# A two-stage sequence kernel: ScalarE's queue issues the early row loads and the last pairs' copies, the last channel is stored in halves, and GpSimd's half tables become copies of 64 partitions

## The chip, the core and the metric

The kernel runs on one core of a Trainium2 chip. The metric is device time in microseconds (us). Engines are named as the profile names them: PE is TensorE's matmuls, PEld its weight loads, DVE is VectorE, ACT is ScalarE, POOL is GpSimd, SP is SyncE, whose queue issues nearly all DMAs here.

## What is computed

The input `x` has 128 batches of 64 channels and 1024 times. Two residual layers follow one another: a small MLP over the channels, with weights chosen by each batch's session, and a long convolution over time whose kernel `K` comes from a sum over 64 complex modes of each channel.

```python
W = W_sess[session_ids]
b = b_sess[session_ids]
h = jnp.einsum('bct,bch->bht', xm, W) + b[:, :, None]
h = jax.nn.gelu(h, approximate=False)
out = jnp.einsum('bht,hs->bst', h, W2) + b2[None, :, None]
...
K = _get_kernel(log_dt, C, log_A_real, A_imag, Lq)
y = jnp.fft.irfft(jnp.fft.rfft(u, n=n) * jnp.fft.rfft(K, n=n)[None], n=n)[..., :Lq]
y = y + u * D[:, None]
...
x = x + _L0_cond_ref(x, itok_B_0_7, _lenS, itok_B_2182_4065, ...)
x = x + _L1_cond_ref(x, L1_cond_log_dt, ..., itok_B_78_3631)
```

Here `xm` is `x` with the channels at and above the batch's count set to zero; both layers' results are masked by a length of the batch. The second layer mixes over time within one channel, so it needs a channel of all batches, while the first layer needs all channels of a batch.

## The kernel before

**Stage 1** runs over 64 pairs of batches (`PAIRS`), with two batches of 64 channels on the 128 partitions. A pair `p` lies in slot `p % 12` of `xt` (`XS` = 12). ScalarE, or VectorE for odd pairs from 40 on, makes the upper fp16 half of the scaled input, VectorE the lower half (`split_hi`, `split_lo`, two pairs ahead); TensorE multiplies (`hidden`, lines 1088 and 1090); ScalarE applies Gelu to the two batches (line 741); TensorE multiplies by `W2` (`output`, line 1100), one pair behind; VectorE adds bias and input in place (`add_mlp`, line 917), which counts `x1_ready` up. TensorE works from products of pair `p` to the output of pair `p - 1`; the products of `p` wait for the first Gelu of `p - 1`, because one pair of PSUM banks is shared.

SP's queue is written out by hand in `stage1`. For each pair it waits for `x1_ready`, stores the pair channel by channel into the DRAM scratch `x1_dram` (`store_x1`, line 327, two DMAs, semaphore `x1_stored[p % 12]`), waits for the stores of pair `p - 2` and loads `x` of pair `p + 10` (line 322), and copies the second weights of a later pair (line 342). Between these stand the steps of the convolution's kernel: after pair 41 it carries the kernel rows through DRAM (`turn_kernel`, lines 389 and 391), at pair 50 it stores the two fp16 halves of the kernel rows (`store_kernel`, lines 398 and 399, four small DMAs, after VectorE's `split_kernel` at pair 48), and at pairs 52 to 55 it loads the first four Toeplitz tables (line 404).

**The hand-over.** Stage 2 needs `xt[:, XO + h, :]` to hold channel `h` of all 128 batches, two rows to a pair. For channels 0 and 1 (`EARLY` = 2) this is put together from six DMAs on the semaphore `c_loaded[h]`: rows 0 to 112 (pairs 0 to 55) and rows 112 to 120 (pairs 56 to 59) come back from `x1_dram` (`load_rows`, line 409), and the rows of pairs 60 to 63 are copied inside SBUF straight from those pairs' slots (`copy_rows`, line 413). A load of rows may only be issued when the pairs in it have been stored. Channels 2 to 4 come in two loads (0 to 112, 112 to 128), channels 5 to 7 whole.

**Stage 2** runs over the 64 channels, eight to a step (`step2`). TensorE transposes the channel's blocks (`turn`, line 1142, waits for `c_loaded`), multiplies by chunk tables (lines 1167, 1172, 1190) and adds what the state carries over (`carried`, line 1199, three matmuls for each of the chunks 1 to 3); the last chunk counts `conv_done`. ScalarE scales both halves of the result (`unscale`, line 791), the first after `conv_done`; VectorE writes them over the channel backwards under the length mask (`finish`, line 978, first half first); SP stores the channel (line 443).

**GpSimd** makes the tables of the convolution during stage 1, in quarters (`in_quarters`). Three tables hold one function on partitions 0 to 63 and another on 64 to 127 (`by_halves` and the lines after it): the first multiplied by a column that is 1 on the upper partitions, the second by its opposite into `outer`, then the sum of both. After the tables it waits for the kernel rows, makes `k_hi` (line 498) and then the first two channels' tables (`gen`, lines 493 and 494).

## Time and profile before

| what | value |
|---|---|
| median of 3 runs | 606.2 us (605.8 to 607.82) |
| the profiled execution | 607.42 us |
| its span | 605.6 us |
| mean granted clock in the span | 0.986 |
| PE busy | 576.2 us (95%) |
| DVE, ACT, POOL busy | 448.7, 401.7, 445.1 us |
| DMA | 145.93 MB, mean 241 GB/s |

The span runs from the first instruction to the last; the profiled execution's own time has 1.8 us around it. Times in the rows below are counted from the span's start. Stage 1 ends at about 243 us. "Busy" says little for PE, whose matmuls overlap; what bounds a stretch is seen from waits and from the chain that ended last.

### The profile page before, as it was taken

What the parts mean: (1) busy time and instruction counts of PE and PEld (TensorE: products, weight loads), DVE (VectorE), ACT (ScalarE), POOL (GpSimd) and SP (SyncE); (2) the same over time, 40 slices, a digit from 0 to 9 for tenths busy, and PEclk for the clock granted to TensorE, in tenths of its full rate; (3) what the DMA queues carried; (4) which work ended last, traced back from release to release, by engine and by line L of the source; (5) the groups of instructions that cost most, each with busy time, mean ns of one, the idle gap of its engine ahead of it and who ended that gap; (6) DMA issues with size and microseconds to landing.
All of it is one profiled execution on the core that took longest, in us unless ns stands there. A gap on an engine that the chain in (4) does not pass through costs nothing.

```text
span 605.6 us, 16926 instructions
## 1 busy us (share of the span) xinstructions
PE 576.2 (95%) x5744; PEld 405.7 (67%) x5744; DVE 448.7 (74%) x809; ACT 401.7 (66%) x703; POOL 445.1 (73%) x550
## 2 busy tenths in 40 slices
PE   6987999999998999499999999999999999999996
PEld 4222333232422322499999999999999999999995
DVE  5685988889699897367777777777777777777774
ACT  3998999999676886255665556655566555665553
POOL 3828999999999200268887888878888788887880
PEclk9997999999999999699999999999999999999999
DMA  6996999999979989747877788877777787777743
GB/s 186 358 306 199 305 307 313 312 323 316 307 220 335 288 268 312 197 161 209 235 229 206 216 215 228 229 206 211 217 229 225 209 208 220 231 226 207 220 108 141
DMA packets 63442, 145.93 MB, mean 241 GB/s; under 512 B 9371, under 2 KB 30630, under 8 KB 63398
## 3 DMA queue, kind: packets, MB, share of 16 engines
q1 hardware_dynamic: 62854, 145.10, 79.2%
q8 instruction: 25, 0.41, 0.3%
q10 hardware_dynamic: 544, 0.27, 0.2%
q14 instruction: 19, 0.16, 0.1%
HBM read 75.90 MB, written 67.27 MB: 236 GB/s over the span
## 4 chain that ended last, share of the span: by engine, by line
PE 88%; ACT 4%; DVE 3%; issue 2%; SPq 1%; DMA 1%; ACTq 0%; DVEq 0%
PE psum L1190 21%; PE psum L1100 15%; PE psum L1088 14%; PE psum L1167 11%; PE psum L1199 10%; PE psum L1142 9%; PE psum L1172 4%; PE psum L1149 2%; ACT hid L741 2%; ACT xs L727 1%; DVE xs L907 1%; DMA ws_raw<-in_L_cond_W_sess_dram 1%; SPq L413 1%; PE psum L1109 1%; DVE xs L898 0%
## 5 line engine op out<-in xcount | busy, mean ns | idle before, releaser
L1190 PE MATMUL psum<-toep,xs 128*128 128x256 f16 (+1 forms) x1536 | 158.9, 247 | 0.0
L741 ACT ACTIVATE hid<-psum,bias_all 128x1024 f32<-128x1024 f32 x128 | 135.7, 1111 | 33.3 <-PE psum L1090 29.9
L785 ACT ACTIVATE state<-psum 128x128 f16<-128x128 f32 x192 | 53.2, 277 | 144.7 <-PE psum L1167 128.8
L1190 PEld LDWEIGHTS psum<-toep,xs 128*128 128x128 f16 x1536 | 131.9, 98 | 10.5
L947 DVE SCALAR_TENSOR_TENSOR xs<-psum,xs 128x512 f16<-128x512 f32 x128 | 88.5, 692 | 52.3 <-ACT xs L774 52.3
L1100 PE MATMUL psum<-hid,w_sb 128*64 128x512 f32 x512 | 124.6, 607 | 1.6 <-ACT k_raw L732 1.1
L907 DVE SCALAR_TENSOR_TENSOR xs<-xt,channel_scale,xs 128x1024 f16<-128x1024 f32 x64 | 93.8, 1465 | 32.0 <-ACT xs L727 31.4
L1088 PE MATMUL psum<-xs,w_tab 64*128 64x512 f16 x384 | 97.6, 389 | 10.5 <-ACT hid L741 7.0
L493 POOL TENSOR_TENSOR gen<-far_u,near_c 128x512 f32 (+2 forms) x66 | 69.5, 1053 | 48.9 <-issue 43.9
L917 DVE SCALAR_TENSOR_TENSOR xt<-psum,b_col,xt 128x512 f32<-128x512 f32 x128 | 90.8, 741 | 9.3 <-PE psum L1100 8.3
L1090 PE MATMUL psum<-xs,w_second 64*128 64x512 f16 x384 | 97.6, 389 | 0.0
L1167 PE MATMUL psum<-xs,in_tab 128*128 128x128 f16 x1152 | 96.3, 220 | 1.0 <-DVE xs L947 0.7
L1088 PEld LDWEIGHTS psum<-xs,w_tab 64*128 x384 | 31.8, 96 | 94.8 <-issue 66.3
L978 DVE COPY_PREDICATED xt<-iota_t,psum 128x512 f32<-128x512 int32 x128 | 93.8, 734 | 1.5 <-ACT psum L791 1.5
L968 DVE SCALAR_TENSOR_TENSOR state<-psum,state 128x128 f16<-128x128 f32 x192 | 54.6, 285 | 52.8 <-ACT state L785 52.8
L494 POOL TENSOR_TENSOR gen<-gen,gen_t 128x512 f32<-128x512 f32 (+1 forms) x66 | 83.0, 1259 | 5.0
L1142 PE MATMUL psum<-ident,xt 128*128 128x128 f32 x512 | 78.9, 278 | 6.1 <-DMA xt<-xt 6.1
L493 POOL TENSOR_TENSOR turn_tab<-turn_hl,ident 128x256 f16<-128x256 f16 x64 | 40.2, 628 | 59.3 <-PE psum L1199 59.3
L774 ACT ACTIVATE xs<-psum 128x512 f16<-128x512 f32 x128 | 75.6, 590 | 8.4 <-PE psum L1142 8.4
L1167 PEld LDWEIGHTS psum<-xs,in_tab 128*128 128x128 f16 x1152 | 75.5, 98 | 3.0 <-issue 1.6
L791 ACT ACTIVATE psum<-psum 128x512 f32<-128x512 f32 x128 | 75.7, 592 | 1.7 <-PE psum L1199 1.7
L1100 PEld LDWEIGHTS psum<-hid,w_sb 128*64 128x64 f32 x512 | 31.3, 137 | 66.6 <-issue 63.8
(154 smaller groups left out, 769.2 us busy)
## 6 DMA issues: line engine op xcount, KB each, us to landing
xt<-in_x_dram SPq DMA_DIRECT2D x64, 512.0 KB, 5.7
x_scratch<-xt SPq DMA_DIRECT2D x128, 256.0 KB, 4.3
out_dram<-xt SPq DMA_DIRECT2D x64, 512.0 KB, 3.0
xt<-x_scratch SPq DMA_DIRECT2D x59, 512.0 KB, 5.2
toep<-k_halves SPq DMA_DIRECT2D x64, 128.0 KB, 5.7
xt<-x_scratch SPq DMA_DIRECT2D x5, 448.0 KB, 5.7
w_second<-w_tab SPq DMA_DIRECT2D x64, 32.0 KB, 4.9
ws_raw<-in_L_cond_W_sess_dram ACTq DMA_DIRECT2D x1, 256.0 KB, 4.0
```

The source lines that it names most:

```text
L493: mul = lambda o, a, b: nc.gpsimd.tensor_tensor(o, a, b, ALU.mult)
L741: nc.scalar.activation(hid[:, p % 2, j, :], flat(hid_banks(p, j)), ACT.Gelu, bias=bias_all[:, 2 * p + j:2 * p + j + 1], scale=UNSCALE).the ...
L907: V.scalar_tensor_tensor(out=xs[:, p % NS, 1, :], in0=xt[:, p % XS, :], scalar=channel_scale[:, p:p + 1], in1=xs[:, p % NS, 0, :], op0=ALU ...
L917: V.scalar_tensor_tensor(out=xt[:, s, cols], in0=mlp_banks[:, half, :], scalar=b2_col[:, 0:1], in1=xt[:, s, cols], op0=ALU.add, op1=ALU.ad ...
L947: V.scalar_tensor_tensor(out=u_lo[:, s % 2, blocks, :].rearrange("p k b -> p (k b)"), in0=turn_bank(q), scalar=SCALE, in1=u_hi[:, s % 2, b ...
L978: V.copy_predicated(xt[:, XO + s % NX, cols], mask[:, cols].bitcast(I32), backwards).then_inc(out_ready, 1)
L1088: M(hid_banks(p, 0)[:, bank, :], w_flat[:, bass.ds(at + weight * HID, HID)], xs[0:H, p % NS, half, cols], start=n == 0, stop=n == 2)
L1090: ins = M(hid_banks(p, 1)[:, bank, :], w_second[H:P, p % NX, weight, :], xs[H:P, p % NS, half, cols], start=n == 0, stop=n == 2)
L1100: ins = M(mlp_banks[j * H:(j + 1) * H, bank, :], w2_sb[:], hid[:, p % 2, j, bank * HALF:(bank + 1) * HALF], start=True, stop=True)
L1142: ins = nc.tensor.transpose(turn_bank(q)[:, b * P:(b + 1) * P], xt[:, XO + s, k * P:(k + 1) * P], ident[:])
L1167: ins = M(state_bank(c), in_tab[:, s % 2, table, b, :], u_halves[half][:, s % 2, PER * c + b, :], start=b == 0 and n == 0, stop=c == 0 and ...
L1190: M(y[:, 0:CHUNK - b * P], u_halves[u][:, s % 2, PER * c + b, :], toep[:, s % NT, half, b * P:CHUNK], start=c % 2 == 0 and b == 0 and n == ...
```

## The change

Five things change.

- The loads of rows 0 to 112 of channels 0, 1 and 2 are issued by ScalarE's queue instead of SP's: channel 0 after the activations of pair 59, behind a wait until pairs 52 to 55 are stored; channels 1 and 2 after those of pairs 61 and 62.
- The copies of pairs 62 and 63 are issued by ScalarE's queue after stage 1, each pair when VectorE has finished it; those of pairs 60 and 61 stay on SP's, now each ahead of its own pair's stores.
- VectorE splits the kernel rows at pair 46 instead of 48, SP stores the halves at pair 46 instead of 50, and loads the Toeplitz tables at pairs 49 to 52 instead of 52 to 55.
- The three half tables of GpSimd are each made by two scaled copies of 64 partitions, in quarters, without the sum.
- `conv_done` is counted twice a channel, after chunk 1 and after chunk 3, ScalarE waits for each half by itself, and SP stores the last channel in two halves of 512 times.

```diff
-        SPLIT_PAIR = 48
+        SPLIT_PAIR = 46
...
+        def load_rows(queue, h, begin, end):
+
+            queue.dma_start(xt[begin:end, XO + h, :], x1_dram[h, begin:end, :]).then_inc(c_loaded[h], 16)
...
                     sp.wait_ge(x1_ready, 2 * p + 2)
-                    if p >= PAIRS - 2:
+                    if PAIRS - 4 <= p < PAIRS - 2:
                         for h in range(EARLY):
                             copy_rows(h, p)
                     store_x1(p)
...
-                    if p == SPLIT_PAIR + 2:
+                    if p == SPLIT_PAIR:
                         store_kernel()
-                    if PAIRS - NX - NT <= p < PAIRS - NX:
-                        if p == PAIRS - NX - NT:
+                    if SPLIT_PAIR + 3 <= p < SPLIT_PAIR + 3 + NT:
+                        if p == SPLIT_PAIR + 3:
                             sp.wait_ge(s_kstored, 64)
-                        load_toeplitz(p - (PAIRS - NX - NT), p - (PAIRS - NX - NT))
-                    if p == PAIRS - 6:
-                        for n in range(PAIRS - XS, PAIRS - NX):
-                            sp.wait_ge(*stored(n))
-                    if p >= PAIRS - 6 and p - (PAIRS - 6) < EARLY + 1:
-                        load_rows(p - (PAIRS - 6), 0, 2 * (PAIRS - NX))
-                    if p == PAIRS - 3:
-                        for n in (PAIRS - 4, PAIRS - 3):
-                            for h in range(EARLY):
-                                copy_rows(h, n)
+                        load_toeplitz(p - SPLIT_PAIR - 3, p - SPLIT_PAIR - 3)
...
-                    sp.wait_ge(out_ready, 2 * h + 2)
-                    store_out(h, s)
+                    if last and s == NX - 1:
+                        for half in range(2):
+                            sp.wait_ge(out_ready, 2 * h + 1 + half)
+                            cols = slice(half * HALF, (half + 1) * HALF)
+                            sp.dma_start(out[:, h, cols], xt[:, XO + s, cols]).then_inc(out_stored[s], 16)
+                    else:
+                        sp.wait_ge(out_ready, 2 * h + 2)
+                        store_out(h, s)
...
-            only_top = lambda o, a: scaled(o, a, is_top[:, 0:1])
-            only_bottom = lambda o, a: scaled(o, a, is_bottom[:, 0:1])
-
-            def by_halves(dst, top, bottom):
-
-                in_quarters(only_top, dst, top)
-                link(in_quarters(only_bottom, outer[:], bottom))
-                link(in_quarters(add, dst, dst, outer[:]))
+            def by_halves(dst, top, bottom, sign):
+
+                link(in_quarters(lambda o, a: scaled(o, a, 1.0), dst[0:N], top[0:N]))
+                link(in_quarters(lambda o, a: scaled(o, a, sign), dst[N:P], bottom[N:P]))
...
-            by_halves(far_u[:, :, 1, :], far_c[:], far_s[:])
-            in_quarters(only_bottom, far_v[:, :, 1, :], far_c[:])
-            link(in_quarters(only_top, outer[:], far_s[:]))
-            link(in_quarters(sub, far_v[:, :, 1, :], far_v[:, :, 1, :], outer[:]))
+            by_halves(far_u[:, :, 1, :], far_c[:], far_s[:], 1.0)
+            link(in_quarters(lambda o, a: scaled(o, a, -1.0), far_v[0:N, :, 1, :], far_s[0:N]))
+            link(in_quarters(lambda o, a: scaled(o, a, 1.0), far_v[N:P, :, 1, :], far_c[N:P]))
...
+                    if p == PAIRS - 5:
+                        for n in range(PAIRS - XS, PAIRS - NX):
+                            act.wait_ge(*stored(n))
+                        load_rows(act, 0, 0, 2 * (PAIRS - NX))
+                    if PAIRS - 4 < p < PAIRS - 4 + EARLY + 1:
+                        load_rows(act, p - (PAIRS - 4), 0, 2 * (PAIRS - NX))
+
+            def copy_last_rows():
+
+                for p in (PAIRS - 2, PAIRS - 1):
+                    act.wait_ge(x1_ready, 2 * p + 2)
+                    for h in range(EARLY):
+                        act.dma_start(xt[2 * p:2 * p + 2, XO + h, :], xt[h:H + h + 1:H, p % XS, :]).then_inc(c_loaded[h], 16)
...
             def unscale(h, s, half):
-                if half == 1:
-                    act.wait_ge(conv_done, h + 1)
+                act.wait_ge(conv_done, 2 * h + 2 - half)
...
-                if c == CHUNKS - 1:
+                if c % 2 == 1:
                     ins.then_inc(conv_done, 1)
```

SP's queue at the end of stage 1, from pair 61's stores on (`x1_ready` is VectorE's count, `x_scratch` the DRAM scratch, `xt<-xt` a copy of one pair's two rows), before:

```order
L327 DMA x_scratch<-xt 64x1024 [waits x1_ready]
L327 DMA x_scratch<-xt 64x1024
L413 DMA xt<-xt 2x1024 x4
L413 DMA xt<-xt 2x1024 [waits x1_ready]
L413 DMA xt<-xt 2x1024
L327 DMA x_scratch<-xt 64x1024 x2
L409 DMA xt<-x_scratch 8x1024 [waits x1_stored10,x1_stored11,x1_stored9,x1_stored8]
L409 DMA xt<-x_scratch 8x1024
L413 DMA xt<-xt 2x1024 [waits x1_ready]
L413 DMA xt<-xt 2x1024
L327 DMA x_scratch<-xt 64x1024 x2
```

and of the change, from pair 61's copies on:

```order
L404 DMA xt<-xt 2x1024 [waits x1_ready]
L404 DMA xt<-xt 2x1024
L331 DMA x_scratch<-xt 64x1024 x2
L331 DMA x_scratch<-xt 64x1024 [waits x1_ready]
L331 DMA x_scratch<-xt 64x1024
L317 DMA xt<-x_scratch 8x1024 [waits x1_stored10,x1_stored11,x1_stored9,x1_stored8]
L317 DMA xt<-x_scratch 8x1024
L331 DMA x_scratch<-xt 64x1024 [waits x1_ready]
L331 DMA x_scratch<-xt 64x1024
```

The four copies of pairs 62 and 63 have left SP's queue, and those of pairs 60 and 61 no longer stand together behind pair 61's stores.

ScalarE's program from pair 59's activations to the splitting of pair 62, before:

```order
L741 ACTIVATE hid<-psum,bias_all 128x1024 [waits h_ready,o_ready]
L741 ACTIVATE hid<-psum,bias_all 128x1024
L741 ACTIVATE hid<-psum,bias_all 128x1024 [waits h_ready,o_ready]
L741 ACTIVATE hid<-psum,bias_all 128x1024
L727 ACTIVATE xs<-xt,channel_scale 128x1024 [waits x_loaded2,h_ready]
```

and of the change:

```order
L733 ACTIVATE hid<-psum,bias_all 128x1024 [waits h_ready,o_ready]
L733 ACTIVATE hid<-psum,bias_all 128x1024
L317 DMA xt<-x_scratch 112x1024 [waits x1_stored6,x1_stored7,x1_stored5,x1_stored4]
L733 ACTIVATE hid<-psum,bias_all 128x1024 [waits h_ready,o_ready]
L733 ACTIVATE hid<-psum,bias_all 128x1024
L719 ACTIVATE xs<-xt,channel_scale 128x1024 [waits x_loaded2,h_ready]
```

A DMA with a wait for four pairs' stores now stands between pair 59's activations and pair 60's.

ScalarE's program from pair 62's activations to the first table of stage 2, before:

```order
L741 ACTIVATE hid<-psum,bias_all 128x1024 [waits h_ready,o_ready]
L741 ACTIVATE hid<-psum,bias_all 128x1024
L741 ACTIVATE hid<-psum,bias_all 128x1024 [waits h_ready,o_ready]
L741 ACTIVATE hid<-psum,bias_all 128x1024
L780 ACTIVATE in_tab<-psum 128x256 [waits gen_turned]
```

and of the change:

```order
L733 ACTIVATE hid<-psum,bias_all 128x1024 [waits h_ready,o_ready]
L733 ACTIVATE hid<-psum,bias_all 128x1024
L317 DMA xt<-x_scratch 112x1024
L733 ACTIVATE hid<-psum,bias_all 128x1024 [waits h_ready,o_ready]
L733 ACTIVATE hid<-psum,bias_all 128x1024
L752 DMA xt<-xt 2x1024 [waits x1_ready]
L752 DMA xt<-xt 2x1024
L752 DMA xt<-xt 2x1024 [waits x1_ready]
L752 DMA xt<-xt 2x1024
L786 ACTIVATE in_tab<-psum 128x256 [waits gen_turned]
```

The load for channel 2 and the four copies have come in; the first table of stage 2 stands behind them.

## Rows read from the trace of the kernel before

**Rows 1.** The page's part 2: granted clock in 40 slices of 15.1 us, in tenths.

```profile
PEclk9997999999999999699999999999999999999999
```

**Rows 2.** Chain that ended last, around the hand-over: start us, us, what.

```profile
243.66 0.47 SPq L413
...
244.69 0.51 SPq L327
...
246.00 0.48 SPq L409
...
247.51 2.02 DMA xt<-xt
```

**Rows 3.** Timeline of the hand-over: start us, us, engine line, form, count [idle before <-releaser].

```profile
238.95 1.61 DVE L917 SCALAR_TENSOR_TENSOR xt<-psum,b_col,xt 128x512 f32<-128x512 f32 x2 [1.61 <-PE psum L1100]
...
241.35 1.61 DVE L917 SCALAR_TENSOR_TENSOR xt<-psum,b_col,xt 128x512 f32<-128x512 f32 x2 [0.79 <-PE psum L1100]
...
249.57 1.97 PE L1142 MATMUL psum<-ident,xt 128*128 128x128 f32 x8 [6.11 <-DMA xt<-xt]
...
252.28 0.80 PE L1167 MATMUL psum<-xs,in_tab 128*128 128x128 f16 x6 [0.75 <-DVE xs L947]
...
260.24 0.50 PE L1167 MATMUL psum<-xs,in_tab 128*128 128x128 f16 x6
...
265.65 0.50 PE L1167 MATMUL psum<-xs,in_tab 128*128 128x128 f16 x6
```

**Rows 4.** Windows: us, busy of five engines (instructions), PEclk, DMA share, GB/s.

```profile
240.00:243.50 3.50, 2.38 (x10) 0.69 (x10) 2.13 (x4) 0.18 (x2) 0.00 (x0) 1.00 0.99 365
...
247.00:249.50 2.50, 0.00 (x0) 0.00 (x0) 0.00 (x0) 0.00 (x0) 1.29 (x2) 0.57 0.40 138
...
48.90:52.80 3.90, 3.88 (x16) 1.29 (x18) 1.28 (x1) 2.80 (x3) 3.65 (x6) 0.50 0.39 139
```

**Rows 5.** SP's timeline at pair 55's stores; landing of the stores of pairs 53 to 55.

```profile
224.21 1.32 SPq L327 DMA_DIRECT2D x_scratch<-xt  x2
...
DMA to landing us min/median/max: 4.9/5.5/5.8
```

**Rows 6.** Timeline of ScalarE and TensorE: pair 60's activations, pair 61's first product.

```profile
228.25 2.12 ACT L741 ACTIVATE hid<-psum,bias_all 128x1024 f32<-128x1024 f32 x2 [1.15 <-PE psum L1090]
...
229.89 0.39 PE L1088 MATMUL psum<-xs,w_tab 64*128 64x512 f16 x1
```

**Rows 7.** Timelines: GpSimd, SP's kernel rows, VectorE's pair 45, TensorE's stall; one landing.

```profile
160.01 1.83 POOL L498 TENSOR_SCALAR far_u<-far_c,is_top 128x256 f32<-128x256 f32 x4
...
169.03 2.80 POOL L498 TENSOR_SCALAR far_v<-far_c,is_bottom 128x256 f32<-128x256 f32 x4
...
184.11 1.01 POOL L496 TENSOR_SCALAR d_col<-d_col 64x1 f32<-64x1 f32 x1
...
185.48 0.40 POOL L498 TENSOR_SCALAR k_hi<-k_rows 64x256 f16<-64x256 f32 x1
...
177.11 0.47 SPq L391 DMA_DIRECT2D k_rows<-k_bounce  x1
...
k_rows<-k_bounce SPq DMA_DIRECT2D x1, 64.0 KB, 2.1
...
181.57 1.40 DVE L917 SCALAR_TENSOR_TENSOR xt<-psum,b_col,xt 128x512 f32<-128x512 f32 x2
...
190.64 0.38 PE L1088 MATMUL psum<-xs,w_tab 64*128 64x512 f16 x1 [1.99 <-DVE xs L907]
```

**Rows 8.** The end: three rows of the chain, and the page's DMA issues (median landing).

```profile
599.42 1.00 PE psum L1199 x9
...
600.44 0.59 ACT psum L791
...
601.79 0.71 DVE xt L978
...
out_dram<-xt SPq DMA_DIRECT2D x64, 512.0 KB, 3.0
```

More of the change, by code:

```diff
@@ L405, in load_toeplitz @@
                              ).then_inc(t_loaded[slot % NT], 16)
-            def load_rows(h, begin, end):
-                sp.dma_start(xt[begin:end, XO + h, :], x1_dram[h, begin:end, :]).then_inc(c_loaded[h], 16)
             def copy_rows(h, p):
```

15 lines of the change are left out of this document (8 added, 7 removed).

## The prediction

> **What bounds the kernel now.** I read the page first. TensorE is busy in nearly every slice, and the row of granted clocks [rows 1] shows where it is not at full speed: one slice near 45 us and one that begins at 242 us, where the first stage (64 pairs of batches through the MLP) hands over to the second (64 channels through the convolution). Then the windowed chain [rows 2], the timeline [rows 3] and the windows [rows 4] of that hand-over. VectorE finishes pair 62 at 238.95 + 1.61 = 240.56 us and pair 63 at 241.35 + 1.61 = 242.96 us; channel 0 is transposed only at 249.57 us, after TensorE idled 6.11 us on a copy `xt<-xt` [rows 3]. From pair 63 to that transpose 6.6 us pass, of which the awaited copy itself takes 2.02 us [rows 2]; the rest is SP's queue, which must first get through the remaining copies of pairs 60 to 62, pair 62's stores at 244.69 us and two 8-row loads from 246.00 us [rows 2]. The DMA engines were meanwhile 0.40 busy, and the granted clock fell to 0.57 in that window [rows 4]. Elsewhere each channel costs 260.24 to 265.65 = 5.41 us of TensorE work [rows 3], which the change leaves alone. So three places count: the hand-over, what the moved issues do to ScalarE in pairs 59 to 63, and the tail.
>
> **The hand-over (the gain).** Channel 0 needs six DMAs: rows 0 to 112, rows 112 to 120, and the copies of pairs 60 to 63. After the change SP copies pairs 60 and 61 as they come (two issues of about 0.5 us [rows 2], inside a pair's time). Pair 62's stores go out at 240.56 us and the 8-row loads right behind them, near 241.8 us instead of 246.00 us. ScalarE issues pair 63's copy at 243.0 us instead of 247.51 us. A copy alone took 2.02 us [rows 2]; the loads stand behind stores, and a store under load took 4.9 to 5.8 us to land [rows 5]. So channel 0 is complete between 242.96 + 2.0 and 241.8 + 5.8 = 247.6, that is 2.0 to 4.6 us after pair 63. I take 2.3 us, near the copy's own row, since the engines now have only pair 62's stores ahead: 6.6 - 2.3 = 4.3 us gained, bounds 2.0 to 4.6.
>
> The Trainium skill ("DMA: Bandwidth & Descriptors", section "Issuing engines are not separate DMA queues") speaks against this: transfers from several issuing engines run on the same 16 DMA engines, and a second issuer saves only issuing time, usually small beside the transfer. By that little but issuing time would be saved, which is rival E's 604.6 us below.
>
> Late next: channel 2. Its last 16 rows can be read only once pair 63's stores have landed, and they come behind two 448 KB loads. In this trace they landed before TensorE came to them; I keep that distance from pair 63.
>
> The clock is the second half of it. It fell during the 6.1 us gap and stayed at the lower level (1.2 GHz) through the first channel: from its first state matmuls at 252.28 us to the next channel's at 260.24 us are 7.96 us, against 5.41 us at 2.4 GHz [rows 3]. A gap of 2.3 us may or may not make it fall: TensorE was idle 1.99 us at 190.64 us without a fall [rows 7], and 6.1 us with one. If it stays up, up to 7.96 - 5.41 = 2.5 us more come back, of which channel 2's rows leave some 1.8 us. The likeliest case leaves this out, because TensorE also has next to nothing to do between its last output, which ends before VectorE's 242.96 us, and channel 0.
>
> **ScalarE in pairs 59 to 63 (a cost).** ScalarE's queue now waits, after pair 59's activations, until pairs 52 to 55 are stored. SP runs behind there: pair 55's stores were issued at 224.21 to 225.53 us and stores of that stretch landed 4.9 to 5.8 us after issue, 5.5 in the median [rows 5], so at about 230.5 us; ScalarE wants pair 60 at 228.25 us [rows 6]. Before the change SP waited for this itself, where nobody was behind it. The change also moves SP's own work. The four small stores of the kernel's halves go ahead of pair 47 instead of 51, which is neutral by pair 55; four Toeplitz loads rather than three precede it, one issue more (some 0.65 us, half of what the two stores took [rows 5]). Against that SP waited for VectorE after the stall at 190.64 us [rows 7], and no Toeplitz load stands between the stores of pairs 52 to 55 any more, so the engines have less queued. I choose 1.3 us for the first and a landing of 4.5 to 5 us for the second, which puts the landing at 228.3 us (227.5 to 231). One issue of 0.5 to 0.9 us follows; pair 60 starts at about 229.1 us, 0.85 us late. Its first activation would have ended near 229.3 us and TensorE's next products started at 229.89 us [rows 6], so about half of that is slack and the first stage ends 0.4 us later; bounds 0 and 2.4 us (landing at 230.5). Loads for channels 1 and 2 and the last copies are issued while TensorE sets the pace (ScalarE idled 1.15 us ahead of pair 60 [rows 6]), at no cost.
>
> **GpSimd and the kernel's halves (nothing, with a cover).** One half table took 160.01 to 169.03 = 9.0 us [rows 7], in 12 instructions of 128 partitions; three such tables go to 8 copies of 64 partitions each. The nearest row is `k_hi<-k_rows`, 64 x 256 in 0.40 us [rows 7]: 8 x 0.40 = 3.2 us a table, some 17 us saved; at the 0.7 us of the slowest old quarter it would still be 10. Nobody waits: GpSimd then only reaches the kernel rows before they arrive. They were issued at 177.11 us and took 2.1 us [rows 7], so from 179.2 us it needs 1.01 + 0.2 + 0.40 and two links, and `k_hi` is ready at 181.1 us instead of 185.88. VectorE now splits at pair 46 instead of 48, reached at 181.57 + 1.40 = 182.97 us: 1.9 us of cover. With GpSimd at its old pace VectorE, and TensorE behind it, would wait 2.9 us. The 1.99 us stall at 190.64 us came from a VectorE split that ran while GpSimd made its first tables; these now come 4.8 us earlier, so I expect the stall to go. That is worth nothing at the end, since ScalarE then waits for pair 55's store from an earlier moment; it lengthens TensorE's gap before pair 61's products from 0.4 to about 2.4 us.
>
> **The tail (a gain).** Channel 63's last nine matmuls take 1.00 us and both halves wait for all [rows 8]. Now the first half is released after three, 0.67 us sooner. ScalarE's second pass still starts at 600.44 us, so VectorE's last copy ends at 600.44 + 0.59 + 0.1 + 0.71 = 601.85 instead of 602.50 us: 0.65. The last store is half as big: a 512 KB store landed in 3.0 us [rows 8], a copy of 8 KB in 2.02 [rows 2], so half of the difference, 0.5, is the most; I take 0.35. Sum 1.0 us, bounds 0.6 and 1.2.
>
> The steady channels gain nothing: ScalarE's half now waits for its own release, but in its queue it stands behind a state that TensorE makes after the whole channel before.
>
> **Sum.** The profiled execution took 607.42 us; 607.42 - 4.3 + 0.4 - 1.0 = 602.5. It lies 1.2 us above the median of the runs shown, 606.2, so on that scale 601.3 us.
>
> **Rivals.**
> A (chance 0.38): as above, clock down once at the hand-over, **601.3 us**.
> B (0.22): the clock stays up there; 1.8 us more, 599.5 us. For it: a gap of 2.3 instead of 6.1 us.
> C (0.22): the clock also falls in the new gap before pair 61. The price is in the fall at 46 us: 3.9 us of work at 0.50 [rows 4], nearly half of it lost, 1.9 us: 603.2 us. For it: the gap adds up to about 2.4 us; against it: 1.99 us passed without a fall [rows 7].
> D (0.12): ScalarE's new wait eats the gain. With pair 55's store landing at 230.5 us, as before, the first stage ends 2.4 us later, with C's clock 4.3 us: 4.3 + 1.0 - 4.3 leaves 1.0, about 605.2 us, no change (0.07 of it). From a landing at 231.5 us on it is slower than before, one for one; past 233.3 us by over 1.8 us, say 609 us (0.05). For it: the queue's landing times of 4.9 to 5.8 us [rows 5] leave SP no margin. Against it: a landing at 233 us would take a delay of SP that no part of the change makes.
> E (0.06): the copies land no sooner because the engines are full; they were 0.99 busy from 240 to 243.5 us [rows 4]. Then only the issue of two copies, 1.0 us, is saved in place of 4.3: 606.2 - 1.0 + 0.4 - 1.0 = 604.6 us.
>
> **Numbers.** 0.3%, or 1.8 us, is about what a measurement can tell from no change. A, B and C are faster by more: 0.82. E and the first part of D are within it, 0.13; the rest of D is slower, 0.05. The range takes in A to C with half a us to one us about each: 598.8 to 604.8 us.
>
> **What would show it.** Right: TensorE's wait for `xt<-xt` falls from 6.1 to about 2 us; ScalarE's queue waits for x_scratch after pair 59, with TensorE idle 1 to 3 us before pair 61's products; `k_lo` runs without VectorE waiting; the last copy of VectorE ends 3.1 us or less before the end. Wrong: a TensorE wait over 4 us near pair 61 (D), or a wait for `x_scratch` at channel 0 or 2 in place of the copy (E); a VectorE wait for `k_hi` would break the cover.

## The result, and the profile after

The changed kernel took 604.34 us (median of 10 runs, 602.67 to 606.26), the kernel before 607.24 us in the same measurement (10 runs, 603.68 to 608.41): a ratio of 0.9955, 95% interval 0.9933 to 0.9977. The forecast gain was 4.9 us; measured are 2.9 us, 1.4 to 4.1 us by the interval. The forecast of 601.3 us lies below the fastest run; the median is just inside the end of its range at 604.8 us.

The profiled execution (606.26 us, span 604.5 us) shows where the gain went. From the timelines of both kernels, stage by stage:

| stretch | before, us | after, us | difference | forecast |
|---|---|---|---|---|
| start to pair 0 ready | 21.34 | 22.39 | +1.05 | 0 |
| pair 0 to pair 55 ready | 196.39 | 195.94 | -0.45 | 0 |
| pair 55 to pair 63 ready | 25.24 | 28.32 | **+3.08** | +0.4 |
| pair 63 to channel 1's state matmuls | 17.28 | 12.79 | **-4.49** | -4.3 |
| from there to the end | 345.38 | 345.04 | **-0.34** | -1.0 |

The first line is no effect of the change: pair 0 was ready between 20.0 and 22.6 us in the profiled executions shown below, whatever the kernel. Without it the lines sum to -2.2 us, near the 2.9 us that the medians differ by.

The hand-over shrank nearly as forecast. The page's clock row, then the timeline (columns as in [rows 3]):

```profile
PEclk9997999999999999799999999999999999999999
```

```profile
245.04 1.61 DVE L922 SCALAR_TENSOR_TENSOR xt<-psum,b_col,xt 128x512 f32<-128x512 f32 x2 [0.79 <-PE psum L1105]
...
249.39 1.97 PE L1147 MATMUL psum<-ident,xt 128*128 128x128 f32 x8 [2.25 <-DMA xt<-xt]
...
259.43 0.50 PE L1172 MATMUL psum<-xs,in_tab 128*128 128x128 f16 x6
...
264.84 0.50 PE L1172 MATMUL psum<-xs,in_tab 128*128 128x128 f16 x6
```

The transposes begin 249.39 - (245.04 + 1.61) = 2.74 us after pair 63 where it was 6.61 us [rows 3], and TensorE's wait for `xt<-xt` fell from 6.11 to 2.25 us. From channel 1 on a channel takes 5.41 us as before. Windows (columns as in [rows 4]) show the clock still falling to the lower level there, behind that shorter gap; the last line is that of the kernel before:

```profile
246.60:249.40 2.80, 0.45 (x3) 0.21 (x3) 0.86 (x4) 0.38 (x1) 0.24 (x1) 0.99 0.69 202
249.30:256.20 6.90, 6.06 (x37) 5.43 (x38) 3.21 (x6) 2.41 (x6) 3.23 (x3) 0.51 1.03 243
...
247.40:257.60 10.20, 7.28 (x43) 6.42 (x44) 3.74 (x7) 3.06 (x7) 0.96 (x1) 0.50 0.84 208
```

Of the 4.49 us in the table 3.87 are the shorter distance. The other 0.62 us lie in channel 0 itself, 10.04 us from the first transposes to channel 1's state matmuls instead of 10.67: the lower clock ended near 256.2 us instead of 257.6 us.

What was not forecast at this size stands in pairs 58 to 61, in the timelines of TensorE and ScalarE:

```profile
222.05 0.38 PE L1093 MATMUL psum<-xs,w_tab 64*128 64x512 f16 x1 [1.30 <-DMA w_second<-w_tab]
...
229.39 0.38 PE L1093 MATMUL psum<-xs,w_tab 64*128 64x512 f16 x1 [0.74 <-DMA w_second<-w_tab]
...
231.62 0.36 ACTq L317 DMA_DIRECT2D xt<-x_scratch  x1
...
232.14 2.12 ACT L733 ACTIVATE hid<-psum,bias_all 128x1024 f32<-128x1024 f32 x2 [3.07 <-PE psum L1105]
...
233.49 0.38 PE L1093 MATMUL psum<-xs,w_tab 64*128 64x512 f16 x1 [0.76 <-ACT hid L733]
```

ScalarE's 3.07 us are put down to TensorE, which had long been done: the row of ScalarE's own queue shows that its load of channel 0 went out only at 231.62 us, 0.09 us after pair 55's second store landed (issued at 226.77 us, 4.8 us to landing). Pair 60's activations thus begin at 232.14 instead of 228.25 us [rows 6]. And TensorE twice waits for the second weights, which SP copies: a wait that the kernel before did not have. Both come from SP's queue; its timeline from the kernel rows on, and the landing of pair 55's two stores:

```profile
174.01 0.59 SPq L384 DMA_DIRECT2D k_bounce<-k_raw  x1
178.85 0.48 SPq L386 DMA_DIRECT2D k_rows<-k_bounce  x1
179.37 1.24 SPq L331 DMA_DIRECT2D x_scratch<-xt  x2
...
226.11 1.45 SPq L331 DMA_DIRECT2D x_scratch<-xt  x2
...
DMA to landing us min/median/max: 3.9/4.3/4.8
```

SP waits 4.25 us between the two DMAs that turn the kernel rows (174.60 to 178.85 us), and from there to pair 55's stores at 226.11 us it issues one DMA after the other with hardly a gap, 5.8 us behind VectorE at pair 42 and 7.8 us at pair 55. In the kernel before the two distances are 4.8 and 6.5 us.

The tail: VectorE and SP, and the landing of the last stores, after; the last line is that of the kernel before for the same place.

```profile
599.70 1.38 DVE L983 COPY_PREDICATED xt<-iota_t,psum 128x512 f32<-128x512 int32 x2 [0.80 <-ACT psum L796]
600.45 0.99 SPq L443 DMA_DIRECT2D out_dram<-xt  x2
...
DMA to landing us min/median/max: 2.5/2.7/2.9
```

```profile
DMA to landing us min/median/max: 2.6/2.6/2.6
```

GpSimd's copies of 64 partitions took 1.5 to 2.9 us for four, and it now waits for the kernel rows:

```profile
156.36 2.94 POOL L495 TENSOR_SCALAR far_u<-far_c 64x256 f32<-64x256 f32 x4
159.38 1.52 POOL L495 TENSOR_SCALAR far_u<-far_s 64x256 f32<-64x256 f32 x4
...
181.06 1.12 POOL L493 TENSOR_SCALAR d_col<-d_col 64x1 f32<-64x1 f32 x1 [11.21 <-DMA k_rows<-k_bounce]
...
182.54 0.40 POOL L495 TENSOR_SCALAR k_hi<-k_rows 64x256 f16<-64x256 f32 x1
...
183.37 2.19 DVE L895 SCALAR_TENSOR_TENSOR k_lo<-k_rows,k_hi 64x256 f16<-64x256 f32 x1
```

### The profile page after: what moved, and what is told of

Read it like the earlier page. It is cut to its first block, busy times and chain, and to the rows that moved or that the text cites. A ratio compares the mean times of both kernels' runs of the same rounds, so it can differ in the third digit from the quotient of the medians.

```text
span 604.5 us, 16995 instructions
## 1 busy us (share of the span) xinstructions
PE 577.1 (95%) x5744; PEld 405.4 (67%) x5744; DVE 444.9 (74%) x809; ACT 401.7 (66%) x703; POOL 430.0 (71%) x538
## 4 chain that ended last, share of the span: by engine, by line
PE 76%; ACT 9%; DVE 4%; issue 4%; DMA 4%; SPq 1%; ACTq 0%; DVEq 0%
PE psum L1195 21%; PE psum L1172 11%; PE psum L1204 10%; PE psum L1147 9%; PE psum L1105 9%; PE psum L1093 9%; ACT hid L733 5%; PE psum L1177 4%; ACT xs L719 3%; PE psum L1154 2%; DMA w_second<-w_tab 2%; DVE xs L912 2%; DVE xt L922 1%; DMA x_scratch<-xt 1%; DMA ws_raw<-in_L_cond_W_sess_dram 1%
## 5 line engine op out<-in xcount | busy, mean ns | idle before, releaser
L1105 PE MATMUL psum<-hid,w_sb 128*64 128x512 f32 x512 | 126.2, 614 | 1.6 <-ACT k_raw L724 1.1
L912 DVE SCALAR_TENSOR_TENSOR xs<-xt,channel_scale,xs 128x1024 f16<-128x1024 f32 x64 | 89.8, 1403 | 34.8 <-ACT xs L719 34.2
L1093 PE MATMUL psum<-xs,w_tab 64*128 64x512 f16 x384 | 97.6, 390 | 12.8 <-ACT hid L733 7.7
```

The lines of the kernel that those rows point to most:

```text
L912: V.scalar_tensor_tensor(out=xs[:, p % NS, 1, :], in0=xt[:, p % XS, :], scalar=channel_scale[:, p:p + 1], in1=xs[:, p % NS, 0, :], op0=ALU ...
L1093: M(hid_banks(p, 0)[:, bank, :], w_flat[:, bass.ds(at + weight * HID, HID)], xs[0:H, p % NS, half, cols], start=n == 0, stop=n == 2)
L1105: ins = M(mlp_banks[j * H:(j + 1) * H, bank, :], w2_sb[:], hid[:, p % 2, j, bank * HALF:(bank + 1) * HALF], start=True, stop=True)
```

## The experiments

Each kernel was timed against the kernel before (ratios; six to twelve runs each, one run for `whole`) and profiled once. The four columns on the right come from that one profiled execution: how far SP's stores of pair 42 stand behind VectorE, when pair 55's stores had landed, how long it is from pair 55 to pair 63, and from pair 63 to the first transpose.

| kernel | ratio to before, 95% interval | SP behind at 42 | 55 ready to landed | 55 to 63 ready | 63 to transposes |
|---|---|---|---|---|---|
| before | 1 | 4.8 | 12.8 | 25.2 | 6.6 |
| after | 0.9955, 0.9933 to 0.9977 | 5.8 | 13.2 | 28.3 | 2.7 |
| act60 | 0.9948, 0.9924 to 0.9972 | 7.1 | 15.9 | 29.9 | 2.3 |
| wfirst | 1.0009, 0.9987 to 1.0032 | 6.4 | 14.1 | 30.8 | 2.6 |
| both | 0.9986, 0.9965 to 1.0008 | 6.2 | 14.8 | 26.6 | 4.3 |
| split48 | 0.9983, 0.9958 to 1.0008 | 5.3 | 15.3 | 32.0 | 2.6 |
| turn_act | 0.9884, 0.9856 to 0.9911 | 0.8 | 12.1 | 27.2 | 2.7 |
| toep_act | 0.9951, 0.9927 to 0.9975 | 5.7 | 12.7 | 27.8 | 2.8 |
| turn_toep | 0.9905, 0.9876 to 0.9933 | 0.5 | 10.8 | 25.9 | 3.0 |
| copies | 0.9972, 0.9948 to 0.9996 | 5.5 | 14.1 | 25.2 | 7.5 |
| turn60 | 0.9894, 0.9860 to 0.9929 | 0.5 | 10.9 | 25.2 | 3.8 |
| rows | 1.0020, 0.9994 to 1.0046 | 5.1 | 12.0 | 27.1 | 4.2 |
| turn_copies | 0.9924, 0.9896 to 0.9952 | 0.3 | 11.4 | 25.2 | 3.1 |
| whole | (one run, 600.63 us) | 0.6 | 10.3 | 25.4 | 3.0 |
| hole | 0.9940, 0.9913 to 0.9966 | 3.3 | 12.9 | 28.0 | 3.2 |
| half | 0.9908, 0.9878 to 0.9939 | 4.1 | 7.8 | 25.2 | 2.8 |
| tiny | 1.0049, 1.0019 to 1.0079 | 5.0 | 18.1 | 33.2 | 3.4 |

Two columns hold a rule. Where ScalarE waits after pair 59 and the clock stays up, pair 63 is ready 15.1 us after pair 55's stores have landed (after, `turn_act`, `toep_act`, `turn_toep`, `rows`, `whole`, `hole`, `tiny`: 15.08 to 15.13). Where nothing waits it is ready 25.2 us after pair 55 (before, `copies`, `turn60`, `turn_copies`, `half`). So the wait is free up to a landing 10.1 us after pair 55 is ready, and costs one for one beyond. In the other four something else comes in: in `act60` and `both` the load stands a pair later (`both` ends 11.7 us after the landing, `act60` waits for the weights instead), in `wfirst` and `split48` the clock fell.

**First round: four small edits of the changed kernel.** The theories were that ScalarE's wait alone made stage 1 longer (S), that SP's queue did, with the weights late too (Q), and that it was chance (N).

`act60`: channel 0's load one pair later on ScalarE's queue.

```diff
-                    if p == PAIRS - 5:
+                    if p == PAIRS - 4:
```

> ScalarE issues channel 0's load of rows 0 to 112 one pair later (after pair 60's activations instead of pair 59's); nothing else differs from the changed kernel. Theory S (ScalarE's wait for pair 55's stores made stage 1 3.7 us longer): its wait ahead of pair 60, 3.07 us in the changed kernel, falls below 1.2 us, pair 63 is ready some 3 us sooner, at 243 to 244 us, and the time is about 601.5 us. Theory Q (SP's queue fell behind; TensorE waits for second weights, 2.3 us in 3 places, and ScalarE's wait is only the rest): the wait for w_second stays near 2 us, pair 63 comes 1 to 1.5 us sooner, about 603 us. Theory N (stage 1 was just longer in that one execution): no difference, 604.3 us.

0.9948, as the changed kernel. In its profiled execution SP was further behind. The load went out at 234.78 us, 0.09 us after pair 55's stores had landed, and held up no activation; but TensorE waited for the weights 4.4 us in 4 places after 218 us, and ScalarE 2.7 us for TensorE. S fails: moving the wait gains nothing while SP is late.

`wfirst`: the second weights first in each pair on SP's queue.

```diff
                     sp.wait_ge(x1_ready, 2 * p + 2)
+                    if p >= 1 and p + NX - 1 < PAIRS:
+                        load_w(p + NX - 1, at[(p - 1) % NX])
...
                         load_x(q)
-                    if p >= 1 and p + NX - 1 < PAIRS:
-                        load_w(p + NX - 1, at[(p - 1) % NX])
```

> SP issues the copy of the second weights first in each pair, ahead of the pair's stores and of the wait for earlier stores; nothing else differs from the changed kernel. Theory Q: TensorE's wait for w_second goes from 2.3 us to 0, but ScalarE still waits for pair 55's stores, which land no sooner (231 to 232 us), so that its wait grows from 3.1 to about 5 us and the time stays within 1 us of 604.3. Theory S: the same time, with no w_second wait either; what tells them apart is whether the two waits add up (this kernel with the later load then 3 us faster than the changed one) or not. Theory N: no difference, no w_second wait to remove in most executions.

1.0009, 3.3 us slower than the changed kernel's ratio gives: a miss. The wait for the weights is gone, as Q says, and ScalarE's grew to 5.35 us. But TensorE then idled 3.71 us, and the clock fell, which no theory had in its sum:

```profile
234.65 0.38 PE L1093 MATMUL psum<-xs,w_tab 64*128 64x512 f16 x1 [3.71 <-ACT hid L733]
```

Here and in `split48` (3.46 us idle) pair 63 came 16.7 instead of 15.1 us after the landing: 1.6 us, the price of a second fall.

`both`: the two edits together.

> Both edits on the changed kernel: the second weights first in each pair, and channel 0's load on ScalarE's queue after pair 60. Theory Q: both waits are gone, pair 63 is ready at 243 us, 3.5 us sooner than in the changed kernel, and the time is 600.5 to 601.5 us. Theory S: no better than with the later load alone. Theory N: 604.3 us.

0.9986: a miss again. The profiled execution has pair 63 at 26.6 us after pair 55, but TensorE then waited 3.8 us for the later load of channel 0. Since `act60` alone stayed at 0.9948, the loss seems to come with the weights being first; no trace shows how, and the two intervals overlap.

`split48`: the kernel's halves and the Toeplitz loads at their old places.

```diff
-        SPLIT_PAIR = 46
+        SPLIT_PAIR = 48
...
-                    if p == SPLIT_PAIR:
+                    if p == SPLIT_PAIR + 2:
                         store_kernel()
...
-                    if SPLIT_PAIR + 3 <= p < SPLIT_PAIR + 3 + NT:
+                    if SPLIT_PAIR + 4 <= p < SPLIT_PAIR + 4 + NT:
```

> The kernel rows are split at pair 48, the halves stored at pair 50 and the Toeplitz tables loaded at pairs 52 to 55, as before the change; all else as in the changed kernel. Theory Q, with the moved issues as what put SP behind: the second weights land as before the change, 1.4 us or more ahead of their use, w_second is waited for under 0.3 us, pair 55's stores land 1 us sooner, and the time is 601.5 to 602.5 us. If SP fell behind for another reason (the whole of stage 1 was already 0.8 to 1.3 us later from pair 38 on), the waits stay and the time is 604.3 us, or more, since the Toeplitz loads now stand between the stores of pairs 52 to 55.

0.9983. The earlier places of the change are no burden; without them most of its gain seems gone, though the intervals overlap. ScalarE waited 6.56 us, and the window of that stretch shows the lower clock in part of it:

```profile
233.00:240.40 7.40, 5.77 (x28) 1.70 (x30) 2.77 (x4) 5.28 (x5) 0.00 (x0) 0.77 0.99 382
```

So SP's lateness stayed as the cause, but not through what the change had moved. What makes SP late was the next question.

**Second round: taking work off SP's queue.** `turn_act`: the two DMAs that turn the kernel rows go to ScalarE's queue, a pair apart.

```diff
-                    if p == K_PAIR + 2:
-                        turn_kernel()
...
+                    if p == K_PAIR + 1:
+                        act.wait_ge(s_kraw, 1)
+                        act.dma_start(k_dram.rearrange("h (a b) -> a h b", b=TB), k_raw[:]).then_inc(s_kbounce, 16)
+                    if p == K_PAIR + 3:
+                        act.wait_ge(s_kbounce, 16)
+                        act.dma_start(k_rows[:], k_dram).then_inc(s_krow, 16)
```

> On the changed kernel, the two DMAs that carry the kernel rows through DRAM are issued by ScalarE's queue, after the activations of pairs 41 and 43, instead of by SP's ahead of pair 42, where SP also waited 4.25 us between them. Theory Q2 (SP's queue works without a gap from 179 to 232 us, and its distance behind VectorE decides when the second weights and pair 55's stores land, not the place of the Toeplitz loads): SP is 1 to 2 us behind VectorE at pair 42 instead of 5.8, pair 55's stores land near 227 us, ScalarE's wait ahead of pair 60 and the waits for w_second are under 0.3 us each, pair 63 is ready at 243 us and the time is 600.5 to 601.5 us, 0.989 of the kernel before. Theory L (the stores land late because the DMA engines are slow there, not because SP issues late): pair 55's stores land after 229.5 us all the same, ScalarE waits 1 us or more, the time is 603 us or more, 0.993.

0.9884: 0.7% better than the changed kernel, the best of the study. SP is 0.8 us behind at pair 42. The windows of 170 to 180 us, the changed kernel first, show what SP's wait had cost: the DMA engines' share rises from 0.70 to 0.95.

```profile
170.00:180.00 10.00, 10.00 (x66) 3.05 (x63) 8.77 (x11) 8.37 (x8) 0.00 (x0) 1.00 0.70 193
```

```profile
170.00:180.00 10.00, 9.12 (x58) 2.77 (x56) 9.52 (x10) 7.31 (x7) 5.76 (x10) 1.00 0.95 317
```

The waits did not vanish: the weights are waited for 0.7 us in 2 places, and the stores land 12.1 us after pair 55, 2.0 us past what is free; the forecast landing of 227 us came out at 228.7. At pair 47 SP is 4.0 us behind again, with the four stores of the kernel's halves ahead of that pair's, and at pair 55 it is 6.6 us behind, where the changed kernel has 7.8. From pair 0 on the two profiled executions differ by 3.4 us: 1.25 before pair 55, 1.15 from there to pair 63, and 0.96 after it, where the lower clock lasted 3.4 us (248.4 to 251.8 us, granted clock 0.51) instead of 6.8. So what stage 1 gains by ScalarE's shorter wait is about a third of it.

`toep_act`: the four Toeplitz loads to ScalarE's queue.

```diff
-                    if SPLIT_PAIR + 3 <= p < SPLIT_PAIR + 3 + NT:
...
+                    if p in range(SPLIT_PAIR + 5, SPLIT_PAIR + 5 + 2 * NT, 2):
+                        n = (p - SPLIT_PAIR - 5) // 2
+                        act.wait_ge(s_kstored, 64)
+                        act.dma_start(toep[:, n, :, :], bass.AP(k_scratch, halves_dram[:, n:n + 1, :].offset,
...
```

> On the changed kernel, the first four Toeplitz loads are issued by ScalarE's queue after pairs 51, 53, 55 and 57, instead of by SP's at pairs 49 to 52. Theory Q2: SP saves 2.9 us of issuing ahead of pair 55's stores, which land near 228.5 us; the waits for w_second go and ScalarE's wait ahead of pair 60 falls to 0 to 1 us: 601.5 to 602.5 us, 0.991. Theory L: no change against the changed kernel, 0.9955, since the same bytes move at the same time.

0.9951, as the changed kernel: L's number. SP took 27.6 us from pair 47's stores to pair 55's with four issues fewer, 28.1 us in the changed kernel; the mean issue of a store took 0.78 instead of 0.64 us. The freed time was filled by slower issues.

`turn_toep`: both.

> Both: the kernel rows and the Toeplitz tables on ScalarE's queue. Theory Q2: nothing waits for SP any more, and the second move adds little to the first: 600 to 601.5 us, 0.988 to 0.990; more only if ScalarE's six issues, some 0.6 us each in pairs in which it idles 1.15 us, delay its activations. Theory L: as the changed kernel, 0.9955.

0.9905, within the interval of `turn_act`: the second move adds nothing.

`copies`: the last pairs' copies alone, on the kernel before.

```diff
-                    if p >= PAIRS - 2:
+                    if PAIRS - 4 <= p < PAIRS - 2:
                         for h in range(EARLY):
                             copy_rows(h, p)
...
+            copy_last_rows()
```

> The kernel before, with one part of the change: the copies of pairs 60 and 61 on SP's queue ahead of those pairs' stores, the copies of pairs 62 and 63 on ScalarE's queue. The row loads of channels 0 to 2 stay on SP's queue, and nothing else is taken over. The forecast's term for the hand-over stands if the transposes of channel 0 begin 2 to 4.6 us sooner after pair 63, and the time falls by 3 to 4.5 us: 0.993 to 0.995 of the kernel before, without any wait of ScalarE ahead of pair 60. If only the issue of two copies is saved, the gain is 1 us, 0.998.

0.9972, 1.7 us of the 3 to 4.5 expected. In the profiled execution there is nothing to see of a gain, so its cause stays open: the transposes came 7.5 us after pair 63, and now wait for the row loads, which SP issued only at 247.15 us:

```profile
247.15 1.10 SPq L405 DMA_DIRECT2D xt<-x_scratch  x2
...
250.04 1.97 PE L1145 MATMUL psum<-ident,xt 128*128 128x128 f32 x8 [7.03 <-DMA xt<-x_scratch]
```

**Third round: the parts, and a better version.** `rows`: the three row loads alone on ScalarE's queue, on the kernel before.

```diff
-                    if p >= PAIRS - 6 and p - (PAIRS - 6) < EARLY + 1:
-                        load_rows(p - (PAIRS - 6), 0, 2 * (PAIRS - NX))
...
+                    if p == PAIRS - 5:
+                        for n in range(PAIRS - XS, PAIRS - NX):
+                            act.wait_ge(*stored(n))
+                        rows_by_act(0)
```

> The kernel before, with another part of the change alone: the loads of rows 0 to 112 of channels 0 to 2 on ScalarE's queue (wait after pair 59); the copies stay where they were. Pair 55's stores land 12.8 us or more after pair 55 is ready, so stage 1 should end 15.1 us after that landing, 2.5 to 4 us later than before. SP is rid of three issues of 0.8 to 1.2 us and of one wait, so channel 0 is complete some 3 us after pair 63 instead of 6.6 if these issues were what held SP up (theory: the row loads give the gain at the hand-over); then the time is as before, 1.000. If the copies' place gives it, the distance stays near 6 us and the time is 1.004 to 1.006.

1.0020: the hand-over shrinks to 4.2 us with the copies where they were, and stage 1 is 1.9 us longer, 15.08 us after the landing. Neither part alone is worth much: SP needs both off its queue.

`turn_copies`: the copies as in `copies`, the kernel rows as in `turn_act`; row loads on SP's queue.

> The kernel before, with the copies as in the change and the kernel rows' two DMAs on ScalarE's queue; the row loads stay on SP's queue, so ScalarE waits for no store. Theory Q2: SP is 1 to 3 us behind VectorE in pairs 58 to 62 where it was 4.7 to 6.2 in the kernel with the copies alone, the transposes begin 3 us after pair 63, stage 1 ends 25.2 us after pair 55, and the time is 602 to 603 us, 0.991 to 0.993. Rival: the three row loads hold SP up by themselves, the transposes again begin 6 us or more after pair 63, and the time is 605.5 us or more, 0.997.

0.9924: as Q2 says. SP is 0.0 to 1.7 us behind in pairs 58 to 62, the transposes come 3.1 us after pair 63, and stage 1 ends 25.2 us after pair 55. Without SP's wait at pair 42 the row loads may not have had to leave its queue. One caution: this execution took 607.11 us, where nine of the twelve took 600.8 to 602.8 us. The clock was at the lower level for 3.4 us from 160.5 and from 191.2 us on, and SP stood still for 2.6 us at 188.5 us because VectorE was not ready, which helped it to be in time.

`turn60`: `turn_act` with the edit of `act60`.

> The kernel rows' two DMAs on ScalarE's queue, and channel 0's row load one pair later (after pair 60). In every kernel so far with ScalarE's wait after pair 59 and an undisturbed clock, stage 1 ended 15.1 us after pair 55's stores had landed, and in those without it 25.2 us after pair 55 was ready. Theory Q2: here the stores land some 12 us after pair 55 is ready, 1.3 us ahead of ScalarE's next look, so nothing waits: pair 63 is ready 25.3 us after pair 55, 1.9 us sooner than with the wait after pair 59, and the time is 599 to 600 us, 0.985 to 0.986. Rival: the load of channel 0, issued 3.3 us later, now lands last and TensorE waits for it at the hand-over: the time stays at 601.2 us, 0.988 or 0.989.

0.9894, the rival's number. ScalarE waits no more (25.2 us), but channel 0's load lands last, and the transposes wait for it:

```profile
243.30 1.97 PE L1144 MATMUL psum<-ident,xt 128*128 128x128 f32 x8 [3.27 <-DMA xt<-x_scratch]
```

`whole`: `turn_act`, the last channel stored in one piece.

```diff
-                    if last and s == NX - 1:
-                        for half in range(2):
-                            sp.wait_ge(out_ready, 2 * h + 1 + half)
...
```

> The kernel with the kernel rows' DMAs on ScalarE's queue, and the last channel stored whole again; its two halves of the result are still released one by one. The forecast's term for the tail takes 0.65 us from the release and 0.35 us from the smaller store. If the second is real, the end comes 0.3 us or more later after VectorE's last copy than with the halves (3.4 us there); if a half lands no sooner, it comes as soon or sooner, 3.1 to 3.4 us.

A half lands no sooner. From VectorE's last copy to the end it took 3.14 us here, 3.1 to 3.3 us in the other kernels that store the channel whole, and 3.2 to 3.7 us in those with two halves. The whole store took 2.6 us to land in `whole`, as in the kernel before; the two halves 2.5 and 2.9 us.

**Fourth round: what holds SP back.** `hole`: the wait put back into `turn_act`, without moving a DMA.

```diff
+                    if p == K_PAIR + 2:
+                        sp.wait_ge(x1_ready, 2 * p + 4)
                     sp.wait_ge(x1_ready, 2 * p + 2)
```

> The faster kernel of before (kernel rows' DMAs on ScalarE's queue), with one wait more: ahead of pair 42 SP waits until pair 43 is ready, 3.3 us in which it issues nothing; the same DMAs in the same order. Theory D (the DMA engines are nearly full in stage 1, 0.96 busy, so a hole in SP's queue is never made up, and that hole alone decides): pair 55's stores land near 13.2 us after pair 55 is ready, as in the changed kernel, instead of 12.1; ScalarE waits for them and the waits for w_second come back; 603 to 604.5 us, 0.993 to 0.9955. Theory W (the gain came from the kernel rows being ready 7 us sooner, and with them GpSimd's and VectorE's work): the time stays at 601.2 us, 0.988 to 0.990.

0.9940, inside what D gives, and its interval is apart from that of `turn_act`. Landing 12.9 us after pair 55, ScalarE waits 3.06 us, the weights are waited for 1.6 us in 2 places. So the hole alone, with no DMA moved, takes most of the gain of `turn_act` away. In the profiled executions 0.8 us of this lies between pairs 55 and 63 and 1.2 us after pair 63; how the hole acts on that last part is not shown.

`half`: fewer bytes, the same issues; the second 512 times of `x` are not loaded for pairs 50 to 63.

```diff
+                cols = slice(0, T if p < K_PAIR + 10 else HALF)
-                sp.dma_start(xt[:, p % XS, :], x[2 * p:2 * p + 2].rearrange("b c t -> (b c) t")).then_inc(x_loaded[p % XS], 16)
+                sp.dma_start(xt[:, p % XS, cols], x[2 * p:2 * p + 2].rearrange("b c t -> (b c) t")[:, cols]).then_inc(x_loaded[p % XS], 16)
```

> The changed kernel, with x of pairs 50 to 63 loaded only in its first 512 times (the second half of those pairs is what the slot held before, so their output is another): the same issues, 256 KB less for each, in all 11 us of the engines' time at the 320 GB/s of this stretch. Theory D: SP's distance behind VectorE, 5 to 8.7 us in pairs 42 to 55, falls by 3 us or more by pair 55; its stores land under 10.5 us after pair 55 is ready, no wait for w_second, ScalarE waits under 0.5 us, stage 1 ends 25.2 to 25.6 us after pair 55, 600 to 601.5 us, 0.988 to 0.990. Theory I (SP's own time for each issue sets the pace): the distances and the time of the changed kernel, 604.3 us, 0.9955.

0.9908, just above D's 0.988 to 0.990 and far from I's 0.9955. The stores land 7.8 us after pair 55, nothing waits for the weights or for those stores, and SP takes 26.2 instead of 28.1 us for pairs 47 to 55. The windows, the changed kernel first:

```profile
180.00:225.00 45.00, 41.72 (x256) 12.58 (x252) 41.33 (x47) 32.95 (x32) 16.22 (x19) 1.00 0.92 288
```

```profile
180.00:225.00 45.00, 42.45 (x262) 12.81 (x260) 41.13 (x48) 34.67 (x34) 13.46 (x14) 1.00 0.81 249
```

`tiny`: more issues, next to no bytes.

```diff
+                    if K_PAIR + 3 <= p < PAIRS - NX:
+                        sp.dma_start(spare[:, p - K_PAIR - 3, :], zeros16[0:1, 0:N]).then_inc(s_spare, 16)
```

> The changed kernel, with one DMA of 128 bytes more on SP's queue in each of pairs 43 to 55: 13 issues, next to no bytes. Theory I: each costs SP 0.5 to 0.6 us, 7 us in all; pair 55's stores land some 20 us after pair 55 is ready instead of 13.2, and the time is 610 us or more, 1.005. Theory D: SP's other issues get shorter by as much, since they wait for the engines anyway; pair 55's stores land within 1.5 us of where they did, and the time is 604 to 606 us, 0.995 to 0.998.

1.0049, I's time. The tiny DMAs took SP 0.59 to 1.15 us each, 9.0 us in all; the stores landed 4.9 us later than in the changed kernel, nearer to I's 7 us than to D's 1.5. TensorE also waited 3.58 us for second weights at 220.99 us, and the clock was at the lower level from there to 224.3 us.

```profile
203.54 1.23 SPq L333 DMA_DIRECT2D x_scratch<-xt  x2
204.81 0.90 SPq L328 DMA_DIRECT2D xt<-in_x_dram  x1
205.84 0.57 SPq L348 DMA_DIRECT2D w_second<-w_tab  x1
206.45 0.60 SPq L369 DMA_DIRECT2D spare<-zeros  x1
```

## Why the prediction was wrong, point by point

**The failed step: the cost of ScalarE's wait in pairs 59 to 63.** The forecast let pair 55's stores land at 228.3 us and took 0.4 us for it, bounds 0 and 2.4; they landed at 231.5 us and it cost 3.1 us. The rule behind the term was right: 228.3 is 10.6 us after pair 55's 217.7, and by the 15.1 and 25.2 us of the table above that costs 0.45 us. The input was wrong. The landing in the kernel before, 12.8 us after pair 55, costs 2.7 us by the same rule; rival D had 2.4 us for it. "I choose 1.3 us for the first" put SP's stores 1.3 us earlier; they came 1.9 us later, 0.6 of it since pair 55 itself came later. The argument was that SP had waited for VectorE after the stall at 190.64 us [rows 7] and would no longer have to. The timelines of VectorE and SP in the kernel before show no such wait:

```profile
190.37 1.40 DVE L917 SCALAR_TENSOR_TENSOR xt<-psum,b_col,xt 128x512 f32<-128x512 f32 x2
...
192.06 1.34 SPq L342 DMA_DIRECT2D w_second<-w_tab  x1
193.44 2.00 SPq L327 DMA_DIRECT2D x_scratch<-xt  x2
```

Pair 47 was ready at 191.77 us and stored from 193.44 us on. With 1.7 us this is where SP came nearest to VectorE between pairs 42 and 55; it stayed 2.6 to 6.5 us behind in the others. There was no slack to give back, and in the changed kernel SP's queue runs with hardly a gap from 178.85 us on.

The 4.25 us in which it stood still at pair 42 (3.8 us in the kernel before) were read only as the path of the kernel rows, not as a hole in the transfers of a stage whose DMA engines are 0.92 busy from 180 to 225 us. In stage 1 of the kernel before no engine but SP itself waited for these stores; the change put ScalarE behind SP, and so behind the hole. `turn_act` and `hole` show the hole's part, taken away and put back: the landing goes from 13.2 to 12.1 and to 12.9 us after pair 55, where 10.1 would be free. So the hole is a part of the lateness and not the whole of it. Both what SP issues (`tiny`) and what the engines carry (`half`, where the landing at 7.8 us costs nothing) keep SP from catching up; four issues fewer with the same bytes did not help (`toep_act`). Why a tiny DMA delays the stores by 0.4 us, neither 0 nor the 0.6 us of its issue, stays open.

**TensorE's waits for second weights were not foreseen.** The same lateness shows there: 2.0 us in 2 places, at 222 and 229 us (the 2.3 us in 3 places of the expectations count another 0.29 us at 11.8 us, before pair 0). In the changed kernel they overlap with ScalarE's wait, since the landing sets the end either way.

**The hand-over was sized nearly right**: the distance shrank by 3.9 us for 4.3, and 0.6 us came from the lower clock's earlier end, which the forecast had left out. But its cause was credited to the copies and the order of pair 62's stores. `copies` and `rows` show that copies and row loads both had to leave SP's queue, which is again SP's lateness: in `turn_copies`, with SP in time, the row loads stay and the distance is 3.1 us, in the one execution that was profiled.

**GpSimd: no wait for `k_hi`, as forecast, but the stall did not go.** `k_hi` was ready at 182.9 instead of 181.1 us and needed by 183.4, a cover of 0.4 instead of 1.9 us. VectorE's `k_lo` took 2.19 us, where it took 0.4 us before; GpSimd worked beside it in both, and what makes the difference is not shown. In place of the 1.99 us at 190.64 us TensorE waits for VectorE's halves in three places: 1.08 us at 186.96, 0.20 at 190.49 and 0.69 at 197.79 us, together as much. From pair 0 to pair 55 the sum is 0.45 us less.

One effect of this may be larger in the medians than in the two executions compared. In the profiled executions of `rows` and `turn_copies`, which keep the old tables, the stall was 2.19 us, the clock was at the lower level for 3.4 us behind it, and pair 0 to pair 55 took 199.5 and 199.7 us. The timed runs of the kernel before (24 in the last round) had mean granted clocks of 0.978 to 0.989, its profiled execution 0.986; the ten of the changed kernel 0.985 to 0.991. No run tests the tables alone.

**The tail was half wrong.** The release by halves gave 0.6 of 0.65 us: from the start of TensorE's last nine matmuls to VectorE's end it took 2.63 instead of 3.23 us. The smaller store gave nothing of 0.35 us: from VectorE's end to the end of the span it took 3.4 us instead of 3.1.

**The rivals.** D named the mechanism, with 0.12 of the chance; it charged C's clock on top, which did not come: before pair 61 TensorE idled 0.76 us, not 2.4, since its waits for weights had used up the rest; in `rows`, without these, it idled 1.72 us, and the clock stayed up too. C's price stands where it did fall (1.6 us in `wfirst` and `split48`, forecast 1.9). B did not come: the clock fell behind a gap of 2.25 us. E's 604.6 us is near the measured time by chance: the distance shrank by 3.9 us, not 1.0. With the rule of the Trainium skill ("DMA: Bandwidth & Descriptors", section "Issuing engines are not separate DMA queues") that a second issuing engine saves only the time to initiate a DMA, usually small beside the DMA itself, the trace agrees in `toep_act`, where four issues moved to ScalarE's queue changed nothing (0.9951). `turn_act` gained 0.7%, 4.3 us, by moving two issues that took 1.1 us together: with them a wait left SP's queue that had held back everything behind it.

## What to carry to other kernels

Before an engine is made to wait for another queue's transfers, read from the trace how far that queue is behind and whether it ever idles. Here SP was 6.5 us behind at pair 55 of the kernel before, with no idle time to make that good, and a wait for its stores was free only up to a landing 10.1 us after the pair. Look for the wait inside the queue, and move that one rather than plain issues: two DMAs with a wait between them, moved to a queue that comes back to them a pair later, gained 0.7% on top of the 0.45% of all five parts of this change; four plain issues gained nothing. A part of a hand-over that frees one of several inputs gains only if the queue delivers the others in time as well.

## What the runs showed of the hardware that was not expected

- The last channel's 512 KB landed in 2.6 us as one store; as two stores of 256 KB, issued 0.66 us apart, they landed in 2.5 and 2.9 us.
- An issue on SP's queue took 0.47 to 0.60 us at its shortest and up to 1.2 us (`w_second`, 218.53 us) and 1.5 us (a store, 192.66 us) where the engines were 0.92 busy; taking issues away made the others longer (stores 0.64 to 0.78 us).
- VectorE's 64 x 256 `k_lo` took 0.4 us in four kernels (`before`, `rows`, `turn_copies`, `half`), 0.7 us in six and 1.9 to 2.6 us in seven, with GpSimd at work beside it in all.
- The clock fell behind an idle time of TensorE of 2.25 us at the hand-over, of 3.46 and 3.71 us ahead of pair 61, of 3.58 us in `tiny`, of 2.19 us near 190 us in `rows` and `turn_copies`, and of 1.10 us near 160 us in these two, `whole`, `half` and `tiny`. It stayed up over the same 1.10 us in the twelve other kernels, over 1.99 us in the kernel before, over 2.55 us in `half` (183.49 us) and over 0.50 to 1.72 us ahead of pair 61.
